# A two-input copy of expert weights on VectorE and a memset behind every scatter on GpSimd, in an attention and mixture-of-experts kernel

## Chip, cores and metric

One Trainium2 chip, one core. The metric is device time in microseconds, the median over the runs shown.

## What is computed

A block of three parts on 16 sequences of 512 tokens with 128 features: half a feed-forward step, attention, and the same half feed-forward step again.

    x = x + 0.5 * ffn(layernorm(x))
    x = x + attention(layernorm(x))
    x = x + 0.5 * ffn(layernorm(x))

The feed-forward step has a shared path, silu(x w_in) * (x w_swiglu) w_out, and eight experts of the same form (128 to 256 to 128). A router picks the two best experts of every token; each gets the token scaled by a sigmoid gate, and the outputs are added. All data are float32.

## The kernel before

The kernel is written engine by engine, in blocks that follow each other on each engine's own queue, with semaphores between engines. Its stages are:

- Routing stage 1: per block of 512 tokens, normalise, score, find the two best experts and each token's row in that expert's region of a DRAM list called pairs. GpSimd sends the rows there with indirect DMAs (L416), two for every 128 tokens, and between them copies the payload of the second expert (L407).
- Expert stage 1, `experts(0)`: 71 tiles of 256 rows each, every tile of one expert. It is the function `experts` (L764) that the change edits.
- Attention, with the second routing woven in. GpSimd there sums the two results of each token (L1059), adds them to X (L1064) and scatters again (L1083).
- Expert stage 2, `experts(1)`: 71 tiles, and 12 half steps of the shared path (256 tokens each, no scatter) spread between them.
- Tail: the results are read back (YF, L1562), summed, added to X, and stored.

Within an expert stage a tile goes through the engines as follows. SyncE loads its 256 rows from pairs into one of ten buffers XS (L905); it may reload a buffer when the scatters of the tile ten before have landed (L904). ScalarE scales the rows by their gates (L913), TensorE transposes them (L980), ScalarE rounds the transposed rows to XSH (L926), VectorE makes the remainder XSL (L851) and copies the expert's weights, 1024 columns, from the table WE to one of two buffers WX (L839, `weights`). TensorE multiplies, twelve matmuls (L971 to L973); ScalarE applies silu (L941), VectorE multiplies (L845, `product`), TensorE multiplies by the second weights (L993), and ScalarE writes the result to YO (L933), one of ten buffers that come free as XS does (L932). GpSimd then sends YO to the DRAM list results by two indirect DMAs of 128 rows (L885), whose row numbers stand in XS.

The order on VectorE is written out in the loop at L865: product of step i, remainder of step i+2, weights of step i+2. On GpSimd it is one loop over the tiles, two scatters each (L881 to L887). Before the next stage reads results, SyncE waits until all scatters have landed (L1046 ahead of attention, L1556 ahead of the tail). In the routing stage VectorE also prepares the low parts of the expert weights, four times, by a subtraction of the shape that one tile's weights have (L590), and in attention it scales the probabilities of two score tiles at a time (L1147).

Of the kernel before, what the change touches and what calls it, by code (L numbers as in the profile page):

```python
# [11 lines left out]
ALU = mybir.AluOpType  # L12
AXX = mybir.AxisListType.X

P = 128
# [3 lines left out]
ds = bass.ds  # L19
# [20 lines left out]
def macaron(nc, batch, wq, bq, wk, bk, wv, bv, wo, bo, router, w_in_sh, w_out_sh, w_sw_sh,  # L40
            w_in_e, w_sw_e, w_out_e, out):
    B, S, D = batch.shape
    E, _, F = w_in_e.shape
# [21 lines left out]
    AB = 3  # L65
    YBUFS = 4
    EARLY = 3
    WOVEN = 6
    LATE = EARLY + WOVEN
    GROUPS = [(0, 1), (1, 4), (4, 8), (8, 12), (12, 16)]  # L70
# [9 lines left out]
    with ExitStack() as ctx:  # L80
        def sb(name, shape, dt=F32, mem=ctx):
            return mem.enter_context(nc.sbuf_tensor(name, shape, dt))

        def sem(name):
            return ctx.enter_context(nc.semaphore(name))

        def sems(name, n):
            return [sem(f"{name}{i}") for i in range(n)]
# [6 lines left out]
        WE = sb("WE", [P, E * 4 * F], F32R)  # L95
# [16 lines left out]
        dest = sb("dest", [P, TOPK, T], I32)  # L112
        pad_rows = sb("pad_rows", [P, 2 * E, ROW])
        pad_at = sb("pad_at", [1, E], I32)
        eps_c = sb("eps_c", [P, 1])
        ints = sb("ints", [P, E * 2], I32)

# [37 lines left out]
        yf_loaded = sems("yf_loaded", YBUFS)  # L155
        scattered1 = sems("scattered1_", RB)
        scattered2 = sems("scattered2_", AB)
        xs_loaded = sems("xs_loaded", XB)
        y_sent = sems("y_sent", XB)
        stored = sems("stored", 2)  # L160
# [545 lines left out]
        def pe_shared(pe, lo, hi, KH, KL, HID):  # L706
            for i in range(lo - 1, hi):
                if i + 1 < hi:
                    b = i + 1
                    for c in range(FC):  # L710
                        pe.wait_ge(k["kept_split"], b - WOVEN + 1)
                        pe.wait_ge(k[f"hid{c}"], NB - WOVEN + b)
                        for g in range(2):
# [6 lines left out]
                if i >= lo:  # L720
                    pe.wait_ge(k["hid0"], NB - WOVEN + i + 1)
                    pe.wait_ge(k["hid1"], NB - WOVEN + i + 1)
                    pe.wait_ge(k["shared_added"], NB - WOVEN + i)
                    for j in range(BT):
# [20 lines left out]
        def dve_shared_step(dve, i, lo, hi, KH, KL, SSG, HID):  # L745
            if lo <= i + 2 < hi:
                b = i + 2
                dve.wait_ge(k["xt_high"], NB - WOVEN + b + 1)
                dve.tensor_tensor(KL[:, b % 2, :], XTR[:, W * b:W * (b + 1)], KH[:, b % 2, :].bitcast(F32),
                                  ALU.subtract).then_inc(k["kept_split"], 1)  # L750
            if lo <= i + 1 < hi:
                b = i + 1
                for c in range(FC):
                    dve.wait_ge(k[f"silu{c}"], NB - WOVEN + b + 1)
                    dve.tensor_tensor(HID[:, b % 2, c * W:(c + 1) * W], bank[3 + 2 * c][:, :], SSG[:, c, :], ALU.mult)\
                       .then_inc(k[f"hid{c}"], 1)
            if lo <= i < hi:
                dve.wait_ge(k["down"], NB - WOVEN + i + 1)
                dve.scalar_tensor_tensor(out=x_block(i), in0=bank[6][:, :].rearrange("p (j d) -> p j d", d=D),
                                         scalar=0.5, in1=x_block(i), op0=ALU.mult, op1=ALU.add)\  # L760
                   .then_inc(k["shared_added"], 1)


        def experts(ffn):  # L764
            done = NT * ffn
            with ExitStack() as own:
# [6 lines left out]
                WX = sb(f"WX{ffn}", [P, 2, 2, 2 * F], F32R, mem=mem)  # L773
# [14 lines left out]
                def is_half(n):  # L788
                    return tile_at[n] is None
# [4 lines left out]
                def half_of(n):  # L794
                    return EARLY + half_at.index(n) // 2, half_at.index(n) % 2

                def half_x(n):
                    b, h = half_of(n)
                    return XTR[:, W * b + 2 * P * h:W * b + 2 * P * (h + 1)]

                def slot(i):
                    return (done + i) % XB

                def turns(i):
                    return (done + i) // XB
# [25 lines left out]
                @block.vector  # L831
                def _(dve):
                    dve.wait_ge(k["table_done"], ffn + 1)
                    no = Numbers(dve, "dve")

                    def weights(n):
                        i = tile_at[n]
                        e = no.expert(i)
                        dve.tensor_copy(WX[:, n % 2, :, :].rearrange("p h f -> p (h f)"),  # L839
                                        WE[:, ds(e * 4 * F, 4 * F)]).then_inc(k["e_weights"], 1)  # L840

                    def product(n):
                        dve.wait_ge(k["e_silu"], past + n + 1)
                        dve.wait_ge(k["e_up1"], past + n + 1)
                        dve.tensor_tensor(HT[:, n % 2, :], bank[4 + n % 2][:, :], SG[:, n % 2, :], ALU.mult)\  # L845
                           .then_inc(k["e_hid"], 1)

                    def low(n):
                        dve.wait_ge(k["xs_high"], past + n + 1)
                        x = half_x(n) if is_half(n) else bank[tile_at[n] % 2][:, 0:2 * P]  # L850
                        dve.tensor_tensor(XSL[:, n % 2, :], x, XSH[:, n % 2, :].bitcast(F32),  # L851
                                          ALU.subtract).then_inc(k["xs_low"], 1)

                    def half_add(n):
                        b, h = half_of(n)
                        dve.wait_ge(k["e_down"], past + n + 1)
                        half = X[:, BT * b + 2 * h:BT * b + 2 * h + 2, :]
                        dve.scalar_tensor_tensor(out=half, in0=bank[6 + n % 2][:, 0:2 * D].rearrange("p (j d) -> p j d", d=D),
                                                 scalar=0.5, in1=half, op0=ALU.mult, op1=ALU.add)\
                           .then_inc(k["half_added"], 1)  # L860

                    no.ahead(0)
                    dve.wait_ge(xs_loaded[slot(0)], 16 * (turns(0) + 1))
                    weights(0)
                    for i in range(-2, ALL):  # L865
                        if 0 <= i:
                            product(i)
                        if i + 3 < ALL and not is_half(i + 3):
                            no.ahead(tile_at[i + 3])
                        if i + 2 < ALL:  # L870
                            low(i + 2)
                            if i + 2 and not is_half(i + 2):
                                weights(i + 2)
                        elif ffn and i == ALL - 2:
                            dve_shared_step(dve, LATE - 2, LATE, NB, KH, KL, None, None)
                        if 0 <= i - 1 and is_half(i - 1):
                            half_add(i - 1)

                @block.gpsimd
                def _(pool):  # L880
                    for i in range(NT):  # L881
                        u = slot(i)
                        pool.wait_ge(k["e_out"], done + i + 1)
                        for j in range(2):
                            pool.indirect_dma_start(  # L885
                                results, bass.IndirectOffsetOnAxis(ap=XS[:, u, j, AT_DEST:AT_DEST + 1].bitcast(U32), axis=0),
                                YO[:, u, j, :], None).then_inc(y_sent[u], 16)  # L887

                @block.sync
                def _(sp):  # L890
                    rows = [sp.alloc_register(f"row{ffn}_{i}") for i in range(SLOTS)]
                    sp.wait_ge(k["table_done"], ffn + 1)
                    for r in range(NW):
                        sp.reg_load(rows, row_of[0:1, r * SLOTS:(r + 1) * SLOTS])
                        if r == 0:
                            sp.wait_ge(k["shared_added"], NB + EARLY if ffn else NB)
                            sent = scattered2 if ffn else scattered1
# [57 lines left out]
                def _(pe):  # L955
# [43 lines left out]
                    for i in range(-2, ALL + 1):  # L999
# [6 lines left out]
                        if 0 <= i - 1 < ALL:  # L1006
                            down(i - 1)

        experts(0)

        with ExitStack() as mem:
# [24 lines left out]
            GE = sb("GE", [P, 2, BT, TOPK], mem=mem)  # L1036
            KH = sb("KHa", [P, EARLY, W], F32R, mem=mem)
            KL = sb("KLa", [P, EARLY, W], F32R, mem=mem)
            SSG = sb("SSGa", [P, FC, W], mem=mem)
# [215 lines left out]
            def _(act):  # L1255
# [77 lines left out]
                def gate(b):  # L1333
                    act.wait_ge(k["topped"], NB + b + 1)
                    if b >= 2:
                        act.wait_ge(k["gated"], NB + b - 1)
                    act.activation(GE[:, b % 2, :, :], TOP[:, b % 2, :, 0:TOPK], ACT.Exp, scale=-1.0)\
                       .then_inc(k["gate_raw"], 1)
# [5 lines left out]
                for i in range(-3, NB + 2):  # L1344
# [35 lines left out]
                    if 0 <= i - 2 < NB:  # L1380
                        gate(i - 2)
                for b in range(EARLY):
                    for c in range(FC):
# [160 lines left out]
        KL = sb("KLf", [P, 2, W], F32R)  # L1544

        experts(1)

        with ExitStack() as mem:
# [77 lines left out]
```

## Time and profile before

| | us |
|---|---|
| median of 3 runs | 954.51 |
| lowest and highest run | 954.27, 958.05 |
| the profiled execution's own time | 955.96 |
| span of the profiled execution, first to last instruction | 954.1 |
| busy in the span: TensorE, VectorE, ScalarE, GpSimd | 829.1, 643.5, 573.9, 662.2 |

The span is what the trace covers; the 1.9 us between it and the execution's own time lie around the program. Busy times are sums over stages with different limits, so they do not tell what ends a stage. A timeline row gives start, duration, engine, line and operation, and in brackets how long the engine stood idle before it and what ended that idle time; "issue" is time in which the engine waited for nothing that the profile shows. A chain row gives start, duration and what it is.

### The profile page before, as it was taken

To read this page: it belongs to the slowest core of one execution; us is meant where nothing else is said; L and a number is where in the kernel's file an instruction comes from. 1 tells how busy PE (TensorE), PEld (TensorE's weight loads), DVE (VectorE), ACT (ScalarE), POOL (GpSimd) and SP (SyncE) were. 2 spreads that over 40 slices of the span, in tenths; PEclk is the share of its full clock that TensorE was granted. 3 is DMA by queue.
4 is the path that set the end of the run, shared out by engine and by line. 5 is a ranking of instruction groups with operands and counts; after the bars stand their busy time and mean duration, and the time that the engine had idled before them with its cause. 6 is when DMAs were issued, how large, how long until landed. Compare 5 with 4: busy or idle time off the path is not lost.

```text
span 954.1 us, 19650 instructions
## 1 busy us (share of the span) xinstructions
PE 829.1 (87%) x5929; PEld 731.7 (77%) x5929; DVE 643.5 (67%) x2034; ACT 573.9 (60%) x1668; POOL 662.2 (69%) x733
## 2 busy tenths in 40 slices
PE   4787777649999999379999999997699999999984
PEld 3576666539999999237777767776599999999973
DVE  6786755626666666157899999786566666666564
ACT  3324132137777777289888989873167777676630
POOL 3888888837777777660788887677557777676754
PEclk9997787869999999789999999998799999999998
DMA  9711111423334333250112211111523333333199
GB/s 240 195 49 49 49 45 51 93 77 95 102 104 110 104 102 93 89 165 1 51 60 79 82 35 41 40 40 40 113 79 89 96 87 94 87 96 88 45 263 272
DMA packets 112921, 88.03 MB, mean 92 GB/s; under 512 B 13426, under 2 KB 102132, under 8 KB 112820
## 3 DMA queue, kind: packets, MB, share of 16 engines
q1 hardware_dynamic: 94816, 51.08, 21.1%
q0 software_dynamic: 17280, 35.69, 11.3%
q8 instruction: 52, 0.85, 0.4%
q14 instruction: 49, 0.40, 0.2%
q10 hardware_dynamic: 724, 0.01, 0.0%
HBM read 43.68 MB, written 43.04 MB: 91 GB/s over the span
## 4 chain that ended last, share of the span: by engine, by line
PE 46%; POOL 31%; issue 9%; DVE 5%; DMA 4%; ACT 3%; SPq 0%; POOLq 0%; DVEq 0%; ACTq 0%
POOL results L885 15%; POOL pairs L416 13%; PE bank L993 8%; PE bank L1457 5%; PE bank L1433 5%; PE bank L971 4%; PE bank L972 4%; PE bank L973 4%; DMA YF<-results 3%; POOL PAY L407 2%; DVE PAY L1171 2%; PE bank L1443 2%; PE bank L980 2%; PE bank L1422 2%; PE bank L1410 1%
## 5 line engine op out<-in xcount | busy, mean ns | idle before, releaser
L885 POOL DMA_INDIRECT results<-YO,XS x284 | 287.1, 1011 | 132.1 <-issue 81.4
L845 DVE TENSOR_TENSOR HT<-bank,SG 128x512 f32<-128x512 f32 x154 | 106.5, 692 | 140.2 <-PE bank L973 140.2
L1083 POOL DMA_INDIRECT pairs<-PAY,POS x128 | 134.9, 1054 | 59.2 <-issue 29.8
L971 PE MATMUL bank<-XSH,WX 128*128 128x256 f32 x568 | 174.0, 306 | 0.0
L973 PE MATMUL bank<-XSH,WX 128*128 128x256 f32 x568 | 162.0, 285 | 0.0
L972 PE MATMUL bank<-XSL,WX 128*128 128x256 f32 x568 | 162.0, 285 | 0.0
L416 POOL DMA_INDIRECT pairs<-PAY,POS x128 | 128.0, 1000 | 40.7 <-issue 19.7
L993 PE MATMUL bank<-WOE,HT 128*128 x1136 | 150.2, 275 | 0.1
L993 PEld LDWEIGHTS bank<-WOE,HT 128*128 128x128 f32 x1136 | 138.1, 192 | 0.5 <-issue 0.5
L941 ACT ACTIVATE SG<-bank 128x512 f32<-128x512 f32 x154 | 92.1, 598 | 58.7 <-PE bank L973 58.7
L913 ACT ACTIVATE XG<-XS 128x128 f32<-128x128 f32 x284 | 110.9, 392 | 26.3 <-DMA XS<-pairs 26.3
L839 DVE CAST WX<-WE 128x1024 fp32r x142 | 99.8, 703 | 16.3 <-DMA XS<-pairs 16.3
L972 PEld LDWEIGHTS bank<-XSL,WX 128*128 128x128 f32 x568 | 110.4, 194 | 0.0
L971 PEld LDWEIGHTS bank<-XSH,WX 128*128 128x128 f32 x568 | 110.1, 194 | 0.0
L973 PEld LDWEIGHTS bank<-XSH,WX 128*128 128x128 f32 x568 | 109.7, 193 | 0.0
L1308 ACT ACTIVATE PR<-bank,NM 128x128 f32<-128x128 f32 x256 | 90.8, 380 | 1.2 <-DVE NM L1124 1.0
L466 ACT ACTIVATE SSG<-bank 128x512 f32<-128x512 f32 x32 | 19.1, 596 | 107.5 <-PE bank L646 107.5
L933 ACT ACTIVATE YO<-bank 128x256 f32<-128x256 f32 x142 | 54.7, 385 | 37.4 <-PE bank L993 36.0
L980 PE MATMUL bank<-ident,XG 128*128 128x128 f32 x284 | 55.7, 279 | 20.5 <-ACT XG L913 20.5
L1457 PEld LDWEIGHTS bank<-V,PT 128*128 128x128 f32 x512 | 63.2, 194 | 6.7 <-issue 6.7
L1433 PE MATMUL bank<-KT,QT 128*128 128x512 f32 x128 | 65.7, 596 | 2.7 <-ACT PR L1308 2.3
L1457 PE MATMUL bank<-V,PT 128*128 128x128 f32 x512 | 67.4, 280 | 0.0
(208 smaller groups left out, 1761.6 us busy)
## 6 DMA issues: line engine op xcount, KB each, us to landing
XS<-pairs SPq DMA_DIRECT2D x142, 130.0 KB, 2.3
Y<-results SPq DMA_DIRECT2D x32, 256.0 KB, 3.3
YF<-results SPq DMA_DIRECT2D x32, 256.0 KB, 4.5
results<-YO,XS POOLq DMA_INDIRECT x284, 2.4
pairs<-PAY,POS POOLq DMA_INDIRECT x256, 2.5
out<-X SPq DMA_DIRECT2D x16, 256.0 KB, 4.5
pairs<-pad_rows SPq DMA_DIRECT2D x16, 130.0 KB, 4.7
pairs<-pad_rows SPq DMA_DIRECT2D x1, 1040.0 KB, 15.2
```

The source lines that it names most:

```text
L416: pool.indirect_dma_start(pairs, bass.IndirectOffsetOnAxis(ap=POS[:, b % RB, j, c:c + 1], axis=0), PAY[:, b % RB, c, j, :], None).then_inc ...
L839: dve.tensor_copy(WX[:, n % 2, :, :].rearrange("p h f -> p (h f)"), WE[:, ds(e * 4 * F, 4 * F)]).then_inc(k["e_weights"], 1)
L845: dve.tensor_tensor(HT[:, n % 2, :], bank[4 + n % 2][:, :], SG[:, n % 2, :], ALU.mult)\
L885: pool.indirect_dma_start(results, bass.IndirectOffsetOnAxis(ap=XS[:, u, j, AT_DEST:AT_DEST + 1].bitcast(U32), axis=0), YO[:, u, j, :], No ...
L913: act.activation(XG[:, i % 2, j, :], XS[:, slot(i), j, 0:D], ACT.Copy, scale=XS[:, slot(i), j, AT_GATE:AT_GATE + 1]).then_inc(k["xs_scaled ...
L971: pe.matmul(ps, wl[:, w], hi, start=True, stop=False)
L972: pe.matmul(ps, wh[:, w], lo, start=False, stop=False)
L973: mm = pe.matmul(ps, wh[:, w], hi, start=False, stop=True)
L993: mm = pe.matmul(chunk(bank[6 + n % 2], j), HT[:, n % 2, (2 * c + j) * P:(2 * c + j + 1) * P], w, start=(c == 0), stop=(c == FC - 1))
L1083: pool.indirect_dma_start(pairs, bass.IndirectOffsetOnAxis(ap=POS[:, b % AB, j, c:c + 1], axis=0), PAY[:, b % AB, c, j, :], None).then_inc ...
L1433: pe.matmul(bank[4 + a % 2][:, :], QT[:, b % 2, a * P:(a + 1) * P], KT[:, b % 2, :], start=True, stop=True).then_inc(s_made[a], 1)
L1457: mm = pe.matmul(chunk(bank[2], a), PT[:, a % 2, g * P:(g + 1) * P], V[:, b % 2, g, :], start=False, stop=(a == BT - 1 and g == G - 1))
```

## The change

In `weights` VectorE no longer copies WE to WX with a one-input copy; it takes the maximum of the weights with themselves, which gives the same values, with two inputs from SBUF. In GpSimd's loop a memset of 288 columns of a new tile SPARE, which nothing reads, follows every scatter; it counts a new semaphore up, and each one waits for the count of the one before it. Both hold for both expert stages.

```diff
+    SPARE_W = 9 * P // 4
...
+        SPARE = sb("SPARE", [P, SPARE_W])
...
+        spare_set = sem("spare_set")
...
                     def weights(n):
                         i = tile_at[n]
                         e = no.expert(i)
-                        dve.tensor_copy(WX[:, n % 2, :, :].rearrange("p h f -> p (h f)"),
-                                        WE[:, ds(e * 4 * F, 4 * F)]).then_inc(k["e_weights"], 1)
+                        we = WE[:, ds(e * 4 * F, 4 * F)]
+                        dve.tensor_tensor(WX[:, n % 2, :, :].rearrange("p h f -> p (h f)"), we, we, ALU.max)\
+                           .then_inc(k["e_weights"], 1)
...
                             pool.indirect_dma_start(
                                 results, bass.IndirectOffsetOnAxis(ap=XS[:, u, j, AT_DEST:AT_DEST + 1].bitcast(U32), axis=0),
                                 YO[:, u, j, :], None).then_inc(y_sent[u], 16)
+                            copies = 2 * (done + i) + j
+                            if copies:
+                                pool.wait_ge(spare_set, copies)
+                            pool.memset(SPARE[:, :], 0.0).then_inc(spare_set, 1)
```

## Rows read from the trace of the kernel before

**Rows 1.** The page: chain that ended last, by engine and line; the costliest group.

```profile
PE 46%; POOL 31%; issue 9%; DVE 5%; DMA 4%; ACT 3%; SPq 0%; POOLq 0%; DVEq 0%; ACTq 0%
POOL results L885 15%; POOL pairs L416 13%; PE bank L993 8%; PE bank L1457 5%; PE bank L1433 5%; PE bank L971 4%; PE bank L972 4%; PE bank L973 4%; DMA YF<-results 3%; POOL PAY L407 2%; DVE PAY L1171 2%; PE bank L1443 2%; PE bank L980 2%; PE bank L1422 2%; PE bank L1410 1%
...
L885 POOL DMA_INDIRECT results<-YO,XS x284 | 287.1, 1011 | 132.1 <-issue 81.4
```

**Rows 2.** Stretches, expert stages 1, 2: us; PE, PEld, DVE, ACT, POOL busy; PEclk; DMA.

```profile
240.00:300.00 60.00, 60.00 (x521) 60.00 (x521) 38.80 (x72) 45.78 (x118) 45.66 (x48) 1.00 0.38 105
...
720.00:800.00 80.00, 80.00 (x695) 80.00 (x694) 51.28 (x97) 57.19 (x146) 56.55 (x55) 1.00 0.32 91
```

**Rows 3.** Timeline of GpSimd, expert stage 1: first, two successive and last scatter.

```profile
213.60 0.96 POOL L885 DMA_INDIRECT results<-YO,XS  x1 [14.03 <-ACT YO L933]
...
300.43 0.96 POOL L885 DMA_INDIRECT results<-YO,XS  x1 [0.30 <-issue]
301.70 0.96 POOL L885 DMA_INDIRECT results<-YO,XS  x1 [0.30 <-issue]
...
394.55 0.97 POOL L885 DMA_INDIRECT results<-YO,XS  x1 [0.30 <-issue]
```

**Rows 4.** Timeline of ScalarE, expert stage 1: YO of two successive tiles.

```profile
301.95 0.39 ACT L933 ACTIVATE YO<-bank 128x256 f32<-128x256 f32 x1 [0.22 <-PE bank L993]
...
304.50 0.39 ACT L933 ACTIVATE YO<-bank 128x256 f32<-128x256 f32 x1 [0.22 <-PE bank L993]
```

**Rows 5.** The chain in order of time: the end of each expert stage.

```profile
394.55 2.24 DMA results<-YO,XS
...
906.37 2.41 DMA results<-YO,XS
```

**Rows 6.** Timeline of GpSimd, expert stage 2: first, group-leading and last scatters.

```profile
698.80 0.96 POOL L885 DMA_INDIRECT results<-YO,XS  x1 [14.50 <-ACT YO L933]
...
716.36 0.96 POOL L885 DMA_INDIRECT results<-YO,XS  x1 [1.71 <-ACT YO L933]
...
748.92 0.96 POOL L885 DMA_INDIRECT results<-YO,XS  x1 [1.70 <-ACT YO L933]
...
894.25 0.96 POOL L885 DMA_INDIRECT results<-YO,XS  x1 [1.70 <-ACT YO L933]
...
906.37 1.15 POOL L885 DMA_INDIRECT results<-YO,XS  x1 [0.30 <-issue]
```

**Rows 7.** Line L590 in the routing stage: ns min/median/max, first and last start.

```profile
L590 DVE TENSOR_TENSOR WE<-stage,WE x4: 1191/1204/1269, 97.6 to 129.7; 128x1024 fp32r<-128x1024 f32 x4
```

**Rows 8.** Timeline of VectorE, expert stage 1: weights, then the next step's product.

```profile
301.85 0.68 DVE L839 CAST WX<-WE 128x1024 fp32r x1
303.46 0.69 DVE L845 TENSOR_TENSOR HT<-bank,SG 128x512 f32<-128x512 f32 x1 [0.93 <-PE bank L973]
```

**Rows 9.** Timeline of GpSimd, start and routing stage: two memsets; a copy between scatters.

```profile
0.82 0.20 POOL L371 MEMSET ident<- 128x128 f32 x1 [0.29 <-POOLq L1615]
...
3.02 1.83 POOL L389 MEMSET pad_rows<- 128x2080 f32 x1
...
101.61 0.97 POOL L416 DMA_INDIRECT pairs<-PAY,POS  x1 [0.30 <-issue]
102.58 0.30 POOL L407 COPY PAY<-PAY 128x128 f32<-128x128 f32 x1
103.05 0.98 POOL L416 DMA_INDIRECT pairs<-PAY,POS  x1 [0.17 <-POOL PAY L407]
```

**Rows 10.** Timeline of VectorE: two operations with both inputs in SBUF.

```profile
97.64 1.19 DVE L590 TENSOR_TENSOR WE<-stage,WE 128x1024 fp32r<-128x1024 f32 x1
...
465.05 1.23 DVE L1147 TENSOR_TENSOR PR<-PR,WG 128x1024 f32<-128x1024 f32 x1
```

**Rows 11.** Timeline of GpSimd: the scatters that started under those two.

```profile
98.30 1.38 POOL L416 DMA_INDIRECT pairs<-PAY,POS  x1 [0.30 <-issue]
...
465.34 1.77 POOL L1083 DMA_INDIRECT pairs<-PAY,POS  x1 [0.31 <-issue]
```

## Prediction

> **What bounds the kernel now.** I read the page first, then stretches, then single engines' timelines. The chain of work that ended last [rows 1] spends 46% of the span on TensorE but 31% on GpSimd, and nearly all of GpSimd's share is scatters, 15% those of the expert stages (L885). So the question for the expert stages is which of the two ends a stage.
>
> The table by stretch [rows 2] shows TensorE busy all the time in both expert stages at a granted clock of 1.00, with GpSimd at 76% in the first and 71% in the second. TensorE alone would look like the only bound. The timelines say otherwise. In the first expert stage a scatter starts every 1.27 us and is preceded by 0.30 us that the profile calls issue, not by a wait for YO [rows 3]: 0.97 + 0.30, back to back. The first and the last of the 142 start 180.95 us apart, 141 steps of 1.28, so this holds for the whole stage. Two scatters make a tile, so GpSimd's lap is 2.54 us. ScalarE writes a YO every 2.55 us [rows 4], which is TensorE's pace. **Both engines have the same lap**, and GpSimd, 76% busy, has nothing to spare. When its last scatter has landed, 2.24 us after its start [rows 5], SyncE may load the next stage's Y2, so whatever GpSimd's queue gains in length the stage gains too.
>
> The second expert stage differs: 12 half steps without scatters stand between the 71 tiles, so scatters arrive in groups, with a wait of about 1.7 us for YO ahead of each group [rows 6]. From 716.36 to 748.92 stand 11 tiles: 2.96 us a tile. There GpSimd has 0.42 us a tile to spare, and behind the last such wait (894.25) five tiles run to the end. The last scatter again releases the tail [rows 5].
>
> **The change, part by part.** VectorE, 142 times: a cast of 128x1024 columns, 0.68 us [rows 8], becomes a two-input operation of the same shape. The kernel has one already, L590, an fp32r result from two SBUF inputs: 1.20 us median [rows 7]. So 0.52 us more a tile. In the timeline [rows 8] a cast starts at 301.85, takes 0.68, and the next product at 303.46; the gap between is 0.93 us. The new operation ends at 303.05, 0.41 us ahead of the product. VectorE itself therefore costs nothing; what hides it is that gap, and without it 142 x 0.52 = 74 us would be at stake.
>
> GpSimd, 284 times: a memset of 288 columns behind a scatter. The only fp32 memsets of the trace on all partitions have 128 columns, 0.20 us, and 2080 columns, 1.83 us [rows 9]: 0.835 ns a column, so 0.20 + 160 x 0.000835 = 0.33 us for 288. Its place is priced by the routing stage, where a copy stands between scatters [rows 9]: it starts when the scatter ends (102.58) and the next scatter starts 0.17 us after it, not 0.30. So a short instruction replaces a gap of 0.30 by its own time plus 0.17. A scatter with its memset then takes 0.96 + 0.33 + 0.17 = 1.46 us, where it took 1.27: 2.92 us a tile. If the gap stayed at 0.30 it would be 1.59; that is the upper end. The lower end is 1.27, the memset going wholly into the gap (a rival below). I take 1.46, by the copy.
>
> The memset's wait is for the memset one scatter earlier, which ended over 1 us before; it costs nothing, no other engine waits on that semaphore, and behind it on GpSimd's queue stands only the next scatter. Who waits for late scatters is SyncE (reload of XS, ten tiles later) and ScalarE (YO's buffer, ten tiles later), so TensorE can run on for some tiles and is then held to GpSimd's pace; the stage's end is GpSimd's either way.
>
> **The two parts meet.** L590's operation ran from 97.64 to 98.83 [rows 10]; a scatter that started in it, at 98.30, took 1.38 us instead of 0.97 [rows 11]. L1147, also two SBUF inputs, ran from 465.05 to 466.28; the scatter of 465.34 took 1.77 us. In both, the scatter is as long as if it began 0.13 us before VectorE's end (98.83 - 0.13 + 0.97 = 99.67, seen 99.68). So such an operation holds up a scatter that starts under it. The Trainium skill, "SBUF — State Buffer", section "Who interferes with whom", says that a tensor_tensor with both inputs in SBUF contends only with GpSimd instructions that read SBUF, and that it was not seen to stall a GpSimd-issued DMA; by that rule the scatters would not wait and the sum would be the second rival's. The rows disagree, so I keep the wait.
>
> How much a lap? Scatter starts are 1.46 us apart, more than 1.20, so one operation catches at most one scatter. At an arbitrary phase it catches one in 1.20/1.46 = 82% of laps, and the mean wait is 1.07 x 1.07 / (2 x 1.20) = 0.48 us: 0.39 us a lap. Ends: 0 (the phase always falls well) and 1.07 (always badly). I take the mean, since VectorE follows TensorE's 2.55 us and GpSimd its own longer lap until the ten buffers tie them. The casts that go also stretched scatters: the mean is 1.011 us against 0.96 unstretched [rows 1], 284 x 0.05 = 14 us in all; laps of 0.96 take that gain in.
>
> **The sum.** Lap 2.92 + 0.39 = 3.31 us, 1.655 a scatter. From the first to the last of 142 scatters are 141 steps: 233.4 us. First stage [rows 3]: it was 394.55 - 213.60 = 180.95, so +52.4. Second [rows 6]: 3.31 is above the 2.96 at which tiles come, so GpSimd never catches up; it was 906.37 - 698.80 = 207.57, so +25.8. Together +78.2 us. The profiled execution took 955.96, 1.45 more than the median of 954.51; on the median the forecast is **1033 us**.
>
> **Rivals.**
> First, **the memset waits as well** under VectorE's operation, as the scatter does. Then a lap has four starts, 0.96 and 0.50 us apart in turn. The next start after VectorE's falls in the long gap in 66% (wait 1.07 - 0.48 = 0.59) and in the short one in 34% (0.82): 0.67 a lap, lap 3.59, 141 x 1.795 = 253.1 us: +72.1 + 45.5 = +118, 1072 us. For it: the scatter waits. Against: a memset takes nothing from SBUF, and no row shows one under such an operation.
>
> Second, **no scatter waits**: the phases settle so that none starts under VectorE's operation, or the rule above holds for these scatters. Lap 2.92: 141 x 1.46 = 205.9, +24.9 in the first stage. In the second, 2.92 is below 2.96, GpSimd is caught up at 894.25 and ends 894.25 + 9 x 1.46 = 907.4, +1.0. Together 980 us. For it: in the first stage scatter and cast already stand in one fixed phase; a 1.20 us operation from 301.85 would end 0.08 us into the scatter of 302.97, less than the 0.13 that count. Against: that phase belongs to equal laps, and the laps will differ.
>
> Third, **not slower**: the memset goes into the 0.30 us of issue, so that scatters stay 1.27 us apart and, with the phase kept, VectorE's operation catches none. It decides at memset plus gap = 0.30. Time 954 to 955 us. For it: that gap is idle. Against: a copy of 0.30 us lengthened scatter to scatter to 1.44 us [rows 9]. The edit itself does what it says: both operations write what was written before, or spare columns.
>
> **How the numbers follow.** Forecast 62%, memset waits 15%, no scatter waits 15%, not slower 4%, and 4% for still more (a gap of 0.30 behind the memset too gives 284 x 0.13 = 37 us on top, 1070; worst phases all along 3.99 a lap, +174). The range goes from the second rival to just above the first: 980 to 1075. What a measurement of this kernel can tell from no change is about 0.5%, 5 us: faster 1%, same 3%, slower 96%.
>
> **What would show it.** Right: in the first stage GpSimd without a wait for YO, memsets of 0.33 us, 0.17 us ahead of the next scatter, many scatters of 1.2 to 2.0 us, each ending about 0.84 us after the end of the operation that replaces L839; first to last scatter about 233 us in both stages; TensorE with idle time in the last two thirds of each; the attention stage and the tail unchanged but shifted. Wrong: scatter starts still 1.27 us apart; memsets stretched to 1 us; scatters all 0.96; VectorE's new operation longer than 1.3 us and the product late behind it; or a granted clock below 1.00 in the stretches of [rows 2], since a TensorE that idles a quarter of its time may lose it and then bound the stage itself.

## Result and the profile after

The changed kernel takes 1039.95 us (median of 10 runs, 1035.24 to 1043.85), the kernel before in the same comparison 954.27 us (10 runs, 953.0 to 958.05): a ratio of 1.0893, 95% interval 1.0871 to 1.0914. Slower by 85.7 us; the forecast was 78 us. The profiled execution took 1035.5 us, span 1033.6, so its 79.5 us over the one of before are what the trace below can account for; it lies at the low end of its runs.

The page's chain that ended last, by engine and by line, has changed sides (compare [rows 1]):

```profile
POOL 59%; PE 19%; issue 10%; DMA 5%; DVE 3%; ACT 2%; SPq 0%; POOLq 0%; ACTq 0%; DVEq 0%
POOL results L889 30%; POOL pairs L419 12%; POOL SPARE L895 9%; POOL pairs L1091 4%; PE bank L1441 4%; PE bank L1465 4%; DMA YF<-results 2%; POOL PAY L410 2%; DVE PAY L1179 2%; PE bank L1451 2%; PE bank L1430 1%; PE bank L1418 1%; PE bank L1407 1%; PE bank L211 1%; DMA results<-YO,XS 1%
```

TensorE's share of the chain fell from 46% to 19%, and GpSimd's scatters (now L889) and memsets (L895) of the expert stages hold 39% of the span. The stretches that answer to [rows 2] show why, with the same columns (us; PE, PEld, DVE, ACT, POOL busy; granted clock; DMA):

```profile
240.00:300.00 60.00, 53.35 (x404) 49.32 (x403) 38.59 (x53) 31.60 (x90) 54.37 (x70) 0.97 0.29 79
...
780.00:840.00 60.00, 60.00 (x520) 60.00 (x520) 50.01 (x73) 42.47 (x108) 54.06 (x74) 1.00 0.30 82
...
900.00:960.00 60.00, 54.95 (x445) 52.10 (x444) 41.62 (x63) 33.53 (x92) 54.35 (x70) 1.00 0.29 79
```

GpSimd is now busy for 90% of every stretch, which is all that its gaps of 0.17 us leave. TensorE idles early in the first expert stage (between 240 and 300 us), but in the second only late.

The view by tile gives, for the scatters of the first and then of the second expert stage, ns min/median/max and the start of the first and last; the last line is all memsets:

```profile
L889 POOL DMA_INDIRECT results<-YO,XS x142: 972/974/2026, 212.5 to 450.1; - x142
...
L889 POOL DMA_INDIRECT results<-YO,XS x142: 964/967/1989, 753.0 to 986.6; - x142
...
L895 POOL MEMSET SPARE<- x284: 352/353/367, 213.8 to 987.6; 128x288 f32 x142
```

From the first to the last scatter it is 237.6 us in the first stage, where it was 180.95 [rows 3], and 233.6 in the second, where it was 207.57 [rows 6]: +56.7 and +26.0. The rest only moved: from the last scatter of one stage to the first of the next 302.9 us (304.3 before), from the last scatter to the span's end 47.0 (47.7), and the first scatter came 1.1 us earlier. The sum is 56.7 + 26.0 - 1.4 - 0.7 - 1.1 = 79.5 us.

How a lap, one tile's round on GpSimd, looks now stands in the timelines of GpSimd and of VectorE over the same 4 us:

```profile
297.86 1.77 POOL L889 DMA_INDIRECT results<-YO,XS  x1 [0.16 <-issue]
299.62 0.37 POOL L895 MEMSET SPARE<- 128x288 f32 x1
300.15 0.97 POOL L889 DMA_INDIRECT results<-YO,XS  x1 [0.16 <-issue]
301.12 0.35 POOL L895 MEMSET SPARE<- 128x288 f32 x1
301.64 0.97 POOL L889 DMA_INDIRECT results<-YO,XS  x1 [0.17 <-issue]
```

```profile
297.57 1.22 DVE L843 TENSOR_TENSOR WX<-WE 128x1024 fp32r x1
298.70 0.68 DVE L849 TENSOR_TENSOR HT<-bank,SG 128x512 f32<-128x512 f32 x1
300.12 0.43 DVE L855 TENSOR_TENSOR XSL<-bank,XSH 128x256 fp32r<-128x256 f32 x1 [0.74 <-ACT XSH L934]
300.47 1.22 DVE L843 TENSOR_TENSOR WX<-WE 128x1024 fp32r x1
```

The scatter of 297.86 started under the operation that ended at 298.79 and ended 0.84 us after that end, at 299.63, as forecast; so did, by 0.83 to 0.85 us, all 86 scatters that began at least 0.035 us into the operation with over 0.15 us of it left. The memset of 301.12 started under the next operation (300.47 to 301.69) and took its plain 0.35 us. Without a wait a scatter with its memset takes 0.97 + 0.35 + 0.17 = 1.49 us.

One case is different: 22 scatters of the two stages began within 0.033 us after the operation's start and were not held, and the operation took 1.28 to 1.29 us instead of 1.21. One of them, and its operation:

```profile
214.31 0.98 POOL L889 DMA_INDIRECT results<-YO,XS  x1 [0.17 <-issue]
```

```profile
214.28 1.28 DVE L843 TENSOR_TENSOR WX<-WE 128x1024 fp32r x1
```

### The profile page after: what moved, and what is told of

It is laid out like the page before. It is cut to its first block, busy times and chain, and to the rows that moved or that the text cites. A ratio compares the mean times of both kernels' runs of the same rounds, so it can differ in the third digit from the quotient of the medians.

```text
span 1033.6 us, 19934 instructions
## 1 busy us (share of the span) xinstructions
PE 852.7 (82%) x5929; PEld 738.9 (71%) x5929; DVE 718.6 (70%) x2034; ACT 559.6 (54%) x1668; POOL 800.9 (77%) x1017
## 4 chain that ended last, share of the span: by engine, by line
POOL 59%; PE 19%; issue 10%; DMA 5%; DVE 3%; ACT 2%; SPq 0%; POOLq 0%; ACTq 0%; DVEq 0%
POOL results L889 30%; POOL pairs L419 12%; POOL SPARE L895 9%; POOL pairs L1091 4%; PE bank L1441 4%; PE bank L1465 4%; DMA YF<-results 2%; POOL PAY L410 2%; DVE PAY L1179 2%; PE bank L1451 2%; PE bank L1430 1%; PE bank L1418 1%; PE bank L1407 1%; PE bank L211 1%; DMA results<-YO,XS 1%
## 5 line engine op out<-in xcount | busy, mean ns | idle before, releaser
L889 POOL DMA_INDIRECT results<-YO,XS x284 | 327.1, 1152 | 73.2 <-issue 45.8
L843 DVE TENSOR_TENSOR WX<-WE 128x1024 fp32r x142 | 174.3, 1227 | 16.4 <-DMA XS<-pairs 16.4
L1001 PE MATMUL bank<-WOE,HT 128*128 x1136 | 157.1, 282 | 0.1
L1001 PEld LDWEIGHTS bank<-WOE,HT 128*128 128x128 f32 x1136 | 140.4, 194 | 4.8 <-issue 0.7
L849 DVE TENSOR_TENSOR HT<-bank,SG 128x512 f32<-128x512 f32 x154 | 105.9, 688 | 38.6 <-PE bank L981 37.5
L855 DVE TENSOR_TENSOR XSL<-bank,XSH 128x256 fp32r<-128x256 f32 x142 | 59.7, 420 | 87.0 <-ACT XSH L934 86.5
L895 POOL MEMSET SPARE<- 128x288 f32 x284 | 101.1, 356 | 0.1
L988 PE MATMUL bank<-ident,XG 128*128 128x128 f32 x284 | 58.5, 289 | 50.6 <-ACT XG L921 50.5
L988 PEld LDWEIGHTS bank<-ident,XG 128*128 128x128 f32 x284 | 33.3, 143 | 59.6 <-ACT XG L921 59.1
```

What stands on the lines that cost most here:

```text
L843: dve.tensor_tensor(WX[:, n % 2, :, :].rearrange("p h f -> p (h f)"), we, we, ALU.max)\
L889: pool.indirect_dma_start(results, bass.IndirectOffsetOnAxis(ap=XS[:, u, j, AT_DEST:AT_DEST + 1].bitcast(U32), axis=0), YO[:, u, j, :], No ...
L895: pool.memset(SPARE[:, :], 0.0).then_inc(spare_set, 1)
L1001: mm = pe.matmul(chunk(bank[6 + n % 2], j), HT[:, n % 2, (2 * c + j) * P:(2 * c + j + 1) * P], w, start=(c == 0), stop=(c == FC - 1))
```

## Experiments

**VectorE's half alone.** The memset and its semaphore are left out.

```diff
-                            copies = 2 * (done + i) + j
-                            if copies:
-                                pool.wait_ge(spare_set, copies)
-                            pool.memset(SPARE[:, :], 0.0).then_inc(spare_set, 1)
```

> Only VectorE's half of the change. Theory (an operation with two SBUF inputs holds up a scatter that starts under it; GpSimd is the second bound of the first expert stage): scatters are again 1.27 us apart when nothing holds them, and 1.27 is more than the 1.07 us in which a start can be caught, so that with equal laps on both engines the phase moves until no start is caught: 954 to 957 us, first to last scatter of the first expert stage 181 to 184 us, VectorE's operation 1.2 us. Rival 1 (the waits keep falling at an arbitrary phase, 0.39 us a lap): 71 x 0.39 = 28 us more in the first expert stage alone, about 982 us or more. Rival 2 (VectorE itself is late by the 0.52 us a tile): up to 74 us more.

Measured: 954.43 us against 953.72, ratio 1.0008 (0.9999 to 1.0018), no difference. First to last scatter of the first stage is 181.1 us. The timeline shows the phase that the theory asked for, GpSimd first:

```profile
298.85 0.96 POOL L889 DMA_INDIRECT results<-YO,XS  x1 [0.30 <-issue]
300.12 0.97 POOL L889 DMA_INDIRECT results<-YO,XS  x1 [0.31 <-issue]
301.40 0.97 POOL L889 DMA_INDIRECT results<-YO,XS  x1 [0.30 <-issue]
```

```profile
299.04 1.21 DVE L843 TENSOR_TENSOR WX<-WE 128x1024 fp32r x1
301.58 1.21 DVE L843 TENSOR_TENSOR WX<-WE 128x1024 fp32r x1
```

The operation ends at 300.25, and the scatter starts at 300.12, just the 0.13 us before it that cost nothing. With equal laps GpSimd was pushed back until its start fell there, and it stayed there, in 65 of the 71 laps of the first stage. In the second stage the waits did not go away:

```profile
L889 POOL DMA_INDIRECT results<-YO,XS x142: 954/968/1907, 695.9 to 903.8; - x142
```

37 of its scatters are stretched, by 17.5 us in all, yet from first to last it is 208.0 us, 207.57 before [rows 6]: there GpSimd's spare time covers them. So this half costs nothing for two reasons, a phase in one stage and spare time in the other. Both rivals fall: VectorE's 0.52 us a tile are covered.

**GpSimd's half alone.** The memset stays, VectorE copies as before.

```diff
-                        dve.tensor_tensor(WX[:, n % 2, :, :].rearrange("p h f -> p (h f)"), we, we, ALU.max)\
+                        dve.tensor_copy(WX[:, n % 2, :, :].rearrange("p h f -> p (h f)"), we)\
```

> Only GpSimd's half of the change; VectorE copies with one input as before, 0.68 us. Theory: the step from scatter to scatter is 1.49 us (0.97 + 0.35 + 0.17) as in the changed kernel, which alone gives 141 x 1.49 - 181 = 29 us in the first expert stage and about 2 in the second, 985 us; the shorter copy catches fewer starts than the two-input operation (a start within 0.55 us of it instead of 1.07), 0.10 us a lap, 7 us a stage: 990 to 1000 us. Rival (the copy holds GpSimd up as long as the two-input operation does, or the memset waits for it as well): 1020 to 1040 us, with memsets longer than 0.37 us.

Measured: 1032.34 us, ratio 1.0827 (1.0809 to 1.0845). The theory's 990 to 1000 was missed, and the rival's sign, longer memsets, is there. GpSimd, then VectorE:

```profile
298.23 0.98 POOL L889 DMA_INDIRECT results<-YO,XS  x1 [0.16 <-issue]
299.21 0.76 POOL L895 MEMSET SPARE<- 128x288 f32 x1
300.14 0.97 POOL L889 DMA_INDIRECT results<-YO,XS  x1 [0.17 <-issue]
```

```profile
298.97 0.73 DVE L843 CAST WX<-WE 128x1024 fp32r x1
```

The cast ended at 299.70; the memset that started under it ended at 299.97, 0.27 us later, and took 0.76 us instead of 0.35. The page's costliest groups of this run, scatter, memset and cast (count, busy us, mean ns, idle before):

```profile
L889 POOL DMA_INDIRECT results<-YO,XS x284 | 292.2, 1029 | 74.1 <-issue 46.3 <-ACT YO L941 27.8
...
L895 POOL MEMSET SPARE<- 128x288 f32 x284 | 131.4, 463 | 0.2
...
L843 DVE CAST WX<-WE 128x1024 fp32r x142 | 118.2, 832 | 18.8 <-DMA XS<-pairs 18.8
```

Memsets are 131.4 - 284 x 0.355 = 31 us longer than plain ones and scatters 292.2 - 284 x 0.967 = 18 us, some 48 us in all; in the changed kernel scatters are 327.1 - 284 x 0.970 = 52 us longer and memsets not at all. So the fast copy holds up the memset as well, which the two-input operation does not, and is itself held (0.83 us in the mean): the 37 casts that started under a memset with over 0.1 us of it left ended 0.55 us after that memset, however much was left. Two halves, almost no cost and 78.6 us, make 85.7 us together, and a cast in place of the two-input operation would have cost nearly as much.

**VectorE's operation in two halves.**

```diff
-                        dve.tensor_tensor(WX[:, n % 2, :, :].rearrange("p h f -> p (h f)"), we, we, ALU.max)\
+                        wx = WX[:, n % 2, :, :].rearrange("p h f -> p (h f)")
+                        dve.tensor_tensor(wx[:, 0:2 * F], we[:, 0:2 * F], we[:, 0:2 * F], ALU.max)
+                        dve.tensor_tensor(wx[:, 2 * F:4 * F], we[:, 2 * F:4 * F], we[:, 2 * F:4 * F], ALU.max)\
```

> The changed kernel with VectorE's operation cut into two of 512 columns, one behind the other, about 0.68 us each. Theory (a scatter waits only for the operation under which it starts): a lap's wait falls from 0.39 to 2 x 0.55 x 0.55 / (2 x 1.49) = 0.20 us, 2 x 71 x 0.19 = 27 us less than the changed kernel: about 1013 us, no scatter longer than 1.55 us. Rival (the second operation follows so closely that the scatter waits for both): about 1040 us, scatters up to 2.0 us.

Measured: 1018.1 us, ratio 1.066 (1.0628 to 1.0692), 21.9 us less than the changed kernel where 27 were expected; a lap of the first stage waits (226.0 - 141 x 1.49) / 71 = 0.22 us, not 0.20. No scatter is longer than 1.49 us in either stage:

```profile
L891 POOL DMA_INDIRECT results<-YO,XS x142: 973/976/1490, 213.1 to 439.1; - x142
...
L891 POOL DMA_INDIRECT results<-YO,XS x142: 964/967/1472, 742.9 to 968.4; - x142
```

A scatter waits for the operation under which it starts and for no other; the rival falls.

**One SBUF input, the same length.** Memsets stay; the weights are taken over by a reduction over an axis of one.

```diff
-                        dve.tensor_tensor(WX[:, n % 2, :, :].rearrange("p h f -> p (h f)"), we, we, ALU.max)\
-                           .then_inc(k["e_weights"], 1)
+                        dve.tensor_reduce(WX[:, n % 2, :, :].rearrange("p h f -> p (h f)"), we.unsqueeze(2),
+                                          AXX, ALU.max).then_inc(k["e_weights"], 1)
```

> The changed kernel, memsets kept, but VectorE takes the weights over by a reduction over a last axis of one element: one SBUF input, one result per column, about as long as the two-input operation (1.2 us). Theory (the second SBUF input is what holds the scatter up): scatters all 0.96 to 0.98 us, step 1.49, first to last scatter 210 us in both expert stages, 985 us. Rival (any operation of 1.2 us at this place, or VectorE's busy time, does it): about 1040 us and scatters up to 2.0 us.

Measured: 985.01 us, ratio 1.0328 (1.031 to 1.0346). The first expert stage's scatters, the memsets and VectorE's operation:

```profile
L889 POOL DMA_INDIRECT results<-YO,XS x142: 967/974/985, 211.8 to 422.2; - x142
...
L895 POOL MEMSET SPARE<- 128x288 f32 x284 | 100.9, 355 | 0.2
...
L843 DVE TENSOR_REDUCE WX<-WE 128x1024 fp32r x142 | 171.6, 1208 | 17.4 <-DMA XS<-pairs 17.4
```

The operation is as long as the two-input one and no scatter of that stage is longer than 0.985 us: 210.4 us from first to last. This separates the two terms of the sum: 31.3 us are the memset's own time on GpSimd (985.01 - 953.72), the other 54 us of the change are waits under the second SBUF input (52 us of longer scatters in the trace). That the number of SBUF inputs counts, and not the kind of operation, stands in the changed kernel's own trace. The product (L849) is a two-input operation too, but one input comes from PSUM. The scatter of 301.64 shown above started under this one and took its plain 0.97 us:

```profile
301.60 0.68 DVE L849 TENSOR_TENSOR HT<-bank,SG 128x512 f32<-128x512 f32 x1
```

26 scatters of that trace started under the product with over 0.15 us of it left, and none took more than 0.985 us. In the one-input run two scatters of the second stage are longer, up to 1.308 us; both started under an operation of the shared path that has two inputs in SBUF (L752).

**A memset of one column.** `SPARE_W = 1`, the rest as in the changed kernel.

> The changed kernel with a memset of 1 column in place of 288; VectorE's two-input operation stays. Theory (a memset takes the place of the 0.30 us of issue and costs its own time plus 0.17): the step is 0.97 + 0.09 + 0.17 = 1.23 us, shorter than the 1.27 without a memset and longer than the 1.07 in which a start is caught, so GpSimd keeps up with TensorE and the phase settles: 952 to 956 us. Rival (a memset behind a scatter costs by being there, its wait and its dispatch, whatever its size): steps of 1.4 us or more, 141 x 0.13 = 18 us and the waits on top, 990 us or more.

Measured: 956.17 us, ratio 1.0015 (1.0003 to 1.0027). The time is nearly the theory's (0.2 us above its 952 to 956), the step is not: the memset takes 0.12 us and the gap is 0.19, so a scatter starts every 1.28 us, not 1.23, as without a memset.

```profile
298.47 0.97 POOL L889 DMA_INDIRECT results<-YO,XS  x1 [0.19 <-issue]
299.44 0.12 POOL L895 MEMSET SPARE<- 128x1 f32 x1
299.75 0.97 POOL L889 DMA_INDIRECT results<-YO,XS  x1 [0.19 <-issue]
```

So 0.31 us behind a scatter are free, and the wait on the semaphore costs nothing that can be seen. In the second stage 37 scatters are stretched, by 18.7 us in all, and GpSimd's spare time covers them as with VectorE's half alone.

**No list of row numbers.** The scatter is replaced by a plain DMA from GpSimd's queue to fixed rows, so the rows do not land where the tokens want them.

```diff
-                            pool.indirect_dma_start(
-                                results, bass.IndirectOffsetOnAxis(ap=XS[:, u, j, AT_DEST:AT_DEST + 1].bitcast(U32), axis=0),
-                                YO[:, u, j, :], None).then_inc(y_sent[u], 16)
+                            pool.dma_start(results[(2 * i + j) * P:(2 * i + j + 1) * P, :],
+                                           YO[:, u, j, :]).then_inc(y_sent[u], 16)
```

> The changed kernel, but each scatter is a DMA of the same 128 rows from the same queue to fixed rows, without the list of row numbers in SBUF: the rows of results land in tile order and not by token, so the output is not the reference's. Theory (what waits under the two-input operation is GpSimd's read of the row numbers at the start of a scatter): no such DMA is longer than its own median by over 0.15 us. Rival (what waits is the making of the descriptors, whatever it reads): many are up to 1.1 us longer than the median, as the scatters were.

Measured: 951.01 us in its one run. All 284 DMAs take 537 to 598 ns, also the 125 that start under the two-input operation with over 0.15 us of it left, as the one of 297.70 does (296.91 to 298.13):

```profile
297.70 0.54 POOL L889 DMA_DIRECT2D results<-YO  x1 [0.86 <-ACT YO L940]
```

```profile
296.91 1.22 DVE L843 TENSOR_TENSOR WX<-WE 128x1024 fp32r x1
```

So the making of a plain DMA's descriptors does not wait. A DMA that takes its row numbers from SBUF waits, one that has none does not. That the read of the numbers is what is held up fits both and is not shown: the two also differ in how long they occupy GpSimd.

**Without memsets, one input; and with one column.** The reduction in the kernel before, and the reduction with `SPARE_W = 1`.

> The kernel before, but with the one-input reduction in place of the cast, no memsets. Theory: nothing of VectorE holds GpSimd up any more in the expert stages; the stretched scatters of the second expert stage (12 us in all) were hidden by GpSimd's spare time there, and the first stage is bound by TensorE at the same lap, so little is left to gain: 952 to 954.5 us. Rival (the stretched scatters did cost time): 942 us.

Measured: 953.22 us against 954.57, ratio 0.9979 (0.9967 to 0.999). The stretched scatters are gone (0.980 us at most), and little is gained, as the theory had it.

> The one-input reduction and a memset of 1 column behind every scatter. Theory: step 1.23 us, lap 2.46, shorter than TensorE's 2.55, so that GpSimd no longer ends a stage some 4 us behind the last YO: about 3.5 us less at the end of the first expert stage and 2 at the end of the second, 947 to 950 us. Rival (the gap of 0.30 us stays beside the memset, or the stage's end is not GpSimd's): 953 us or more.

Measured: 952.29 us, ratio 0.9974 (0.9961 to 0.9986). The theory's 947 to 950 was missed, and the rival's 953 or more was not reached either: the step stays 1.27 us, since memset and gap together fill what the gap was. Both are a little faster than the kernel before, by less than the 0.5% set as the bound.

## Why the prediction was right, step by step

- **GpSimd as second bound with no time to spare in the first expert stage: right.** Its lap's growth went into the stage in full, +56.7 us against +52.4 forecast; in the second stage +26.0 against +25.8.
- **The memset's price: right in its form, a little small.** The gap behind it is 0.17 us as the copy's rows [rows 9] said. The memset took 0.353 us, not 0.33, and the unstretched scatter 0.97 rather than 0.96 in the first stage, so the plain step is 1.49 instead of 1.46. That is 141 x 0.03 = 4.2 us, the whole difference of the first stage.
- **The wait under VectorE's operation: right.** Forecast 0.39 us a lap. In the first stage 237.6 - 141 x 1.49 = 27.5 us over 71 laps, 0.39; in the second 233.6 - 141 x 1.485 = 24.2 us, 0.34. That it belongs to the second SBUF input and not to VectorE's 1.2 us is shown by the one-input run, that it depends on the operation's length by the two halves.
- **Its size came out partly by luck.** The forecast took an arbitrary phase. In the first stage 58 scatters started under the operation, the forecast's 82% of laps, and in the second 64; but 6 of the one and 16 of the other began within 0.033 us after the operation's start and were not held at all, where the formula has its longest waits. In the second stage the match is two misses that cancel: the longer plain step adds 141 x 0.025 = 3.5 us, the shorter waits take off 71 x 0.05 = 3.6 us.
- **VectorE's longer operation hidden: right**, shown by its half alone.
- **The first rival** falls: 284 memsets between 352 and 367 ns. The Trainium skill, "SBUF — State Buffer", section "Who interferes with whom", says that a VectorE operation with two SBUF inputs contends with a GpSimd instruction that reads SBUF, not with one that only writes it; the memsets agree. **The second rival** (980) is what the one-input run gives, 985, when the wait is taken away by other means. **The third** falls: memset and gap are 0.52 us where 0.30 were free.
- **Rule against row.** The prediction kept the wait on the rows, against what it cites from the Trainium skill, "SBUF — State Buffer", section "Who interferes with whom": that a tensor_tensor was not seen to stall a DMA of GpSimd's. The runs show where each holds: what the Trainium skill says for the plain DMA without a list (537 to 598 ns), the rows for the one with a list in SBUF (up to 2026 ns). The same section of the Trainium skill says that a copy or cast in a two-port mode and GpSimd block each other fully, whichever issues first; the memset of 0.76 us under the cast agrees, and so do the casts that ended 0.55 us after a memset. That the cast ran in such a mode is an inference from its 0.68 us, where the one-input reduction took 1.21.
- **Missed:** TensorE's idle time in the second stage. The prediction had it in the last two thirds; up to 880 us, over half of the stage, TensorE was still full, and only behind that it idled. The granted clock fell to 0.97 from 240 to 300 us and to 0.94 from 300 to 360, where TensorE was busy for 53.35 and 52.37 of 60 us and the clock before was 1.00. That is one of the prediction's signs of being wrong, but what it was to mean did not follow: that stage's 237.6 us are GpSimd's steps and waits alone. And what the removed cast would have done to memsets was not asked; it did not enter the sum, but the run with the cast missed by it.
- Of the 85.7 us, 79.5 are in the trace; that the median of the changed kernel lies 4.5 us above its profiled execution, and that of the kernel before 1.7 us below its own, stays unexplained.

## What to carry to other kernels

An engine that is 76% busy can be a bound: look for the busy time and the gap that repeats behind every instruction, and compare the lap with that of the engine that looks full. Before putting work on GpSimd, price it as its own time plus the gap behind it minus the gap that it replaces, and look which VectorE operations it runs beside. Here a two-input operation from SBUF held up an indirect DMA that started under it for the rest of its length, a fast one-input copy held up memsets too, and a one-input reduction of the same length neither. Here the waits cost nothing where the two engines had equal laps, as they settled into a phase without them, and where GpSimd had time to spare; with a longer lap on GpSimd they cost about their mean.

## What the runs showed of the hardware that was not expected

- The 0.68 us cast cost GpSimd about as much (48 us) as the 1.22 us two-input operation (52 us), since it holds up memsets too (0.35 to 0.89 us).
- Two engines with laps of 2.54 us locked at the very edge: the scatter started at 300.12, 0.13 us before VectorE's operation ended at 300.25, and so in 65 of 71 laps of the first stage.
- A scatter that began within 0.033 us after the start of the two-input operation was not held (22 times in the changed kernel); the one that began 0.035 us after it was, by 1.05 us.
- A memset of one column does not shorten the step from scatter to scatter: 0.12 + 0.19 us took the place of 0.30.
- A plain DMA of 128 rows occupied GpSimd for 0.54 us, the indirect one for 0.97.
